# The causal mask of half the attention units moves from TensorE to VectorE

## The chip, the cores and the metric

The kernel runs on one core of a Trainium2 chip. The metric is device time in microseconds (us) of one execution; the time before is the median of three runs, 709.45 us (709.33 to 710.06). A difference of about 0.2% is what such a measurement can tell from none. The five engines of the core each work through their own instruction stream in order: PE (TensorE, matmuls), DVE (VectorE), ACT (ScalarE), POOL (GpSimd) and SP (SyncE, which here issues all DMAs). They meet only at semaphores.

## What is computed

Two layers on 16 sequences of 256 tokens with 128 channels. The first layer is a grouped-query attention with rotary embedding and causal mask beside a spiking feed-forward part; the second is an RWKV block beside a frequency-domain linear map.

```python
xn = _layernorm(x)
x = x + _L0_attn_ref(xn, Wq, Wk, Wv, Wo) + _L0_ffn_ref(xn, W_fc, W_proj)
xn = _layernorm(x)
x = x + _L1_attn_ref(xn, ...) + _L1_ffn_ref(xn, ...)

# in _L0_attn_ref: 16 query heads, 4 key/value heads, head size 64
scores = jnp.einsum('bkgqd,bkpd->bkgqp', qg, k) * scale
causal = jnp.tril(jnp.ones((s, s), dtype=bool))
scores = jnp.where(causal, scores, jnp.float32(-1e+30))
probs = jax.nn.softmax(scores, axis=-1)

# in _L1_attn_ref
rwkv = sr * _wkv(att_time_decay, att_time_first, k, v)
x = _lin(x, short_W) + _lin(rwkv, att_Wo)
```

## The kernel before

The 16 sequences are worked in 8 chunks of two (512 columns). A chunk has 24 attention *units*, 12 per sequence. Units 0 to 3 of a sequence are the first q tile (128 queries, which see 128 keys): four heads each, 4 x 128 = 512 score columns. Units 4 to 11 are the second q tile (128 queries, 256 keys): two heads each, 2 x 256 columns. Units 12 to 23 repeat this for the second sequence.

A unit goes through the engines like this. PE's `score` step works for two units at a time, into the two score banks `s_bank0` and `s_bank1` in PSUM (matmuls at L612, `k_rot`, `q_rot`). A last matmul of each unit, at L617, adds the causal mask to the diagonal blocks: `identb` times `maskb`, both bf16, 128x512 for a unit of the first tile and 128x256 for one of the second; it is this matmul that raises `s_done`. DVE's `score` step (L953, `negmax`) takes the row maxima out of the bank, ACT's `exps` (L793, `probs`) the exponentials and, with a second instruction, their sums (`den`); DVE inverts these (`rden`, L1010), POOL multiplies (L1171), PE turns the probabilities (L629, `t_bank`) and ACT copies them out (L809, `probsT`), PE weighs the values with them (L647, `o_bank`). A score bank is used again by the next pair of units, once `exps` has read it.

Around the units lie the steps of the other stages, each for some chunk near by: layer norm of the tokens (`x_tok`, L947, then a chain of small DVE operations), its transpose (PE L557, ACT L830 `xnT`, DVE L1019 `xnT_rest`, the low part of a split into two), the projections (PE L572 to L574: `wk`, `wq`, `wv`, and `wfc` for the feed-forward part, all of which need `xnT_rest`), rotary embedding (DVE L1027 and L1028, POOL L1178, then SP's DMAs into `q_rot` and `k_rot`), the output projection (PE L594, `o_T` x `wo`), and the RWKV block. The end of that block's recurrence is a chain on DVE: `quot` (L1095, L1097), its reciprocal in two halves (L1101, twice 256 columns), `num` (L1105) and `rwkv` (L1109). PE's step `x2` then adds two matmuls in one bank: `short` (L729), and `a_wo` x `rwkv` (L731), which waits for `rwkv_ready`.

What sets the order: tables of places. `LAGS` gives each engine's unit steps a distance from the unit's number, `EACH_SEQUENCE` and `EACH_CHUNK` give every other step a place in units, `HEAD` and `TAIL` other places at the start and the end; the steps of each engine are sorted by place and written out in that order. The program is then a start, the chunks 0 and 1, a rolled loop over chunks 2 to 6, chunk 7 and a tail. `WARM` counts groups of matmuls that compute nothing that is used (L564, in pairs, into a score bank); they stand at places in the head and the tail.

The score step of PE before, whose last three lines are the mask (`nk` is the unit's number of keys per head, `n` its heads):

```python
                for lane in range(2):
                    diag = heads(s_bank[(u + lane) % S_BUFS], n)[:, :, nk - P:nk]
                    mm(diag, identb[:], maskb[:].unsqueeze(1).broadcast_to([P, n, P]), start=False, stop=True,
                       skip_group_check=True).then_inc(s_done, 1)
```

Of the kernel before, what the change touches and what calls it, by code (L numbers as in the profile page):

```python
# [43 lines left out]
for b_ in range(NB):  # L44
    for t_ in range(2):
        for g_ in range(2):
# [23 lines left out]
    PE: {"weigh": (-3.31, 5.005, 5.005, 3.37), "score": (0.01, 0.01, 0.01, 0.01), "turn": (3.29, 2.54, 2.99, 2.72)},  # L70
    ACTS: {"exps": (-0.11, -0.8, 0.1, -0.82), "copy": (2.47, 1.68, 2.27, 2.41), "leave": (12.28, 4.51, 8.54, 3.28)},
    DVE: {"top": (-0.11, -1.06, 0.44, -0.55), "rden": (0.86, 0.82, 1.6, 0.84)},
    POOL: {"norm": (0.55, 1.01, 1.34, 0.85)},
# [3 lines left out]
    PE: {"xnT": 2.33, "rope0": 3.1, "rope1": 3.17, "rope2": 5.03, "V": 5.33, "rope3": 6.57, "fc0": 7.64,  # L77
          "rope4": 7.8, "fc1": 9.6, "y": 11.2},
    ACTS: {"lna": 1.19, "xnT": 1.62, "V": 5.63, "fc0": 6.47, "fc1": 8.88, "y": 10.65},
    DVE: {"ln": 0.14, "xnT": 2.18, "rope0": 3.64, "rope1": 4.08, "rope2": 5.93, "rope3": 6.8, "rope4": 8.38},  # L80
    POOL: {"ln": 0.2, "rope0": 3.6, "rope1": 5.72, "rope2": 5.92, "fc0": 7.38, "rope3": 8.22, "rope4": 8.27,
          "fc1": 9.4},
# [2 lines left out]
EACH_CHUNK = {
    PE: {"att0/0": 24.85, "att1/0": 24.98, "att0/1": 30.47, "att1/1": 31.35, "x1t": 32.26, "zhT": 36.54,
          "zT": 40.15, "k": 42.81, "v": 45.75, "r": 45.81, "my": 46.17, "x2": 51.65, "x2t": 52.84, "gT": 57.48,
          "kk0": 59.36, "kk1": 60.43, "kk2": 61.27, "gr": 61.95, "kk3": 62.7, "kv0": 64.75, "kv1": 65.06},
    ACTS: {"x1t": 31.65, "x1n": 35.43, "zhT": 36.28, "zT": 40.05, "v": 45.36, "wkv2": 45.67, "r": 46.7,
          "x2": 51.48, "x2t": 51.9, "x2n": 52.95, "gT": 58.09, "kk0": 59.26, "kk1": 59.72, "kk2": 61.46,  # L90
          "gr": 61.47, "kk3": 62.24},
    DVE: {"lif0": 12.31, "lif1": 16.8, "xadd": 17.71, "x1/0": 24.22, "x1/1": 32.04, "x1s": 33.01, "mix": 38.82,
          "wkv0": 44.32, "wkv1": 45.38, "my": 47.34, "wkv3": 47.57, "wkv4": 48.16, "wkv6": 48.54, "wkv5": 50.2,
          "wkv7": 50.31, "x2s": 53.27, "gmix": 59.4, "kv1": 65.06, "fin": 69.95},
    POOL: {"x1s": 34.02, "diff": 36.93, "wkv2": 47.29, "wkv4": 48.2, "x2s": 52.39, "fx": 54.28, "gT": 57.61,
          "kk0": 58.95, "kk1": 60.87, "kk2": 61.2, "kk3": 62.51},
    SP: {"cm": 0, "fin": 71.59},
}
HEAD = {
    PE: {"xnT/0": -9.72, "rope0/0": -9.1, "rope1/0": -5, "rope2/0": -4.04, "rope3/0": -3.05, "V/0": -3.04,  # L100
          "rope4/0": -2.98, "warm7": -2.34, "warm6": -1.96, "fc0/0": 0.97, "fc1/0": 1.59, "y/0": 4.01,
          "dft0": 7.11, "dft1": 9.87, "dft2": 10.21},
    ACTS: {"lna/0": -13.34, "xnT/0": -7.75, "V/0": -4.64, "fc0/0": 0.94, "fc1/0": 1.48, "y/0": 3.2, "dft0": 6.98,
          "dft1": 9.04, "dft2": 11.22},
    DVE: {"ln/0": -18.5, "cut0": -13.45, "xnT/0": -12, "cut1": -10.24, "rope0/0": -6.16, "rope1/0": -3.77,
          "rope2/0": -3.29, "rope3/0": -2.97, "cut2": -2.91, "rope4/0": -0.13, "cut3": -0.04},
    POOL: {"ln/0": -18.47, "rope0/0": -13.28, "rope1/0": -10.69, "rope2/0": -6.74, "rope3/0": -4.24,
          "rope4/0": 0.04, "fc0/0": 1.63, "fc1/0": 2.43},
    SP: {"load0": -12.81, "load1": 2.79, "load3": 4.74, "load4": 11.54, "load2": 17.12},
}  # L110
TAIL = {
    PE: {"x1t@0": 4.27, "x2": 4.48, "x2t": 5.54, "gT": 9.01, "x1t@1": 9.42, "warm0": 9.75, "zhT@0": 15.16,
# [7 lines left out]
    ACTS: {"x1t@0": 3.59, "x2": 4.66, "x2t": 4.86, "x1n@0": 5.53, "x2n": 6, "gT": 8.45, "zhT@0": 8.52,  # L120
# [1157 lines left out]
```

## Time and profile before

| | before |
|---|---|
| median of 3 runs | 709.45 us |
| profiled execution, its own time | 711.51 us |
| its span in the trace | 709.7 us |
| PE busy, share of the span | 657.7 us, 93% |
| DVE busy | 495.6 us, 70% |
| ACT busy | 504.7 us, 71% |
| POOL busy | 480.2 us, 68% |
| PE matmuls of the mask (L617) | 45.1 us busy, 192 instructions |
| DVE row maxima (L953) | 123.5 us busy, 192 instructions |

The profile is of one execution. Busy times of matmuls overlap each other, since they are pipelined: the distance from one start to the next says more of what one costs than its duration. A chunk of the loop takes 79.8 us, read as the distance between the same score step of two chunks. In the head (up to about 40 us) and the tail (from about 636 us) the engines wait for each other more than in between.

### The profile page before, as it was taken

What the parts mean: (1) busy time and instruction counts of PE and PEld (TensorE: products, weight loads), DVE (VectorE), ACT (ScalarE), POOL (GpSimd) and SP (SyncE); (2) the same over time, 40 slices, a digit from 0 to 9 for tenths busy, and PEclk for the clock granted to TensorE, in tenths of its full rate; (3) what the DMA queues carried; (4) which work ended last, traced back from release to release, by engine and by line L of the source; (5) the groups of instructions that cost most, each with busy time, mean ns of one, the idle gap of its engine ahead of it and who ended that gap; (6) DMA issues with size and microseconds to landing.
All of it is one profiled execution on the core that took longest, in us unless ns stands there. A gap on an engine that the chain in (4) does not pass through costs nothing. (4 is left out here: it accounts for less than half of the span.)

```text
span 709.7 us, 15072 instructions
## 1 busy us (share of the span) xinstructions
PE 657.7 (93%) x4328; PEld 459.8 (65%) x4328; DVE 495.6 (70%) x1211; ACT 504.7 (71%) x1619; POOL 480.2 (68%) x476
## 2 busy tenths in 40 slices
PE   4598999899999999999999999999999999997856
PEld 4476777667756777567756777567756777555444
DVE  6365655688658885778659885778658885675762
ACT  1378776877797777877797777877797777874422
POOL 3375847576887678686887678686787678645443
PEclk9799999999999999999999999999999999999979
DMA  4232312030211202020211202020211202000000
GB/s 129 79 90 72 98 42 65 9 79 19 53 31 41 72 17 64 8 79 24 52 30 40 70 18 63 9 80 22 53 29 41 70 21 56 2 16 0 1 15 15
DMA packets 35463, 31.50 MB, mean 44 GB/s; under 512 B 6112, under 2 KB 32480, under 8 KB 35424
## 3 DMA queue, kind: packets, MB, share of 16 engines
q1 hardware_dynamic: 35424, 31.03, 16.3%
q8 instruction: 18, 0.29, 0.2%
q14 instruction: 21, 0.17, 0.1%
HBM read 7.94 MB, written 2.10 MB: 14 GB/s over the span
## 5 line engine op out<-in xcount | busy, mean ns | idle before, releaser
L1171 POOL TENSOR_TENSOR probs<-probs,rden 128x512 f32<-128x512 f32 x192 | 205.8, 1078 | 104.6 <-DVE rden L1010 104.6
L793 ACT ACTIVATE probs<-s_bank,negmax 128x256 f32<-128x256 f32 (+1 forms) x512 | 208.5, 437 | 55.8 <-DVE negmax L953 55.8
L953 DVE TENSOR_REDUCE negmax<-s_bank 128x2 f32<-128x512 f32 (+1 forms) x192 | 123.5, 685 | 102.7 <-PE s_bank L617 102.6
L809 ACT ACTIVATE probsT<-t_bank 128x512 f32<-128x512 f32 x192 | 115.5, 627 | 18.6 <-PE t_bank L629 18.6
L612 PE MATMUL s_bank<-k_rot,q_rot 64*128 64x256 f32 (+1 forms) x1024 | 111.1, 347 | 14.0 <-ACT probs L793 7.9
L612 PEld LDWEIGHTS s_bank<-k_rot,q_rot 64*128 64x128 f32 x1024 | 76.9, 190 | 64.3 <-issue 50.3
L793 ACT ACTIVATION_READ_ACCUMULATOR probs<-s_bank,negmax 128x1 f32 x512 | 114.1, 223 | 0.0
L629 PE MATMUL t_bank<-ident,probs 128*128 128x128 f32 x768 | 111.7, 274 | 2.0 <-POOL probs L1171 2.0
L1178 POOL TENSOR_TENSOR direct<-direct,crossed 128x512 f32<-128x512 f32 x80 | 101.2, 1274 | 10.8 <-DVE crossed L1028 9.2
L629 PEld LDWEIGHTS t_bank<-ident,probs 128*128 128x128 f32 x768 | 88.9, 140 | 24.7 <-issue 19.2
L647 PE MATMUL o_bank<-probsT,v_sb 128*64 128x256 f32 (+1 forms) x640 | 104.6, 440 | 0.3
L1156 POOL TENSOR_TENSOR small<-small,m_half 128x2 f32<-128x2 f32 (+2 forms) x34 | 39.4, 1160 | 53.1 <-DVE small L940 49.9
L1027 DVE TENSOR_TENSOR direct<-w_bank,rot 128x512 f32<-128x512 f32 x80 | 54.1, 676 | 22.1 <-PE w_bank L574 21.3
L647 PEld LDWEIGHTS o_bank<-probsT,v_sb 128*64 128x64 f32 x640 | 37.7, 137 | 38.2 <-issue 23.8
L594 PE MATMUL w_bank<-o_T,wo 128*128 128x256 f32 x256 | 59.1, 379 | 0.0
L1028 DVE TENSOR_TENSOR crossed<-w_bank,rot 128x512 f32<-128x512 f32 x80 | 54.3, 679 | 0.0
L818 ACT ACTIVATE o_T<-o_bank 128x512 f32<-128x512 f32 x64 | 40.2, 629 | 17.0 <-PE o_bank L647 16.7
L594 PEld LDWEIGHTS w_bank<-o_T,wo 128*128 128x128 f32 x256 | 47.4, 190 | 6.5
L1218 POOL TENSOR_TENSOR hid<-hid 128x512 f32<-128x512 f32 (+1 forms) x36 | 34.7, 970 | 20.6 <-ACT hid L898 19.9
L617 PE MATMUL s_bank<-maskb,identb 128*128 128x256 bf16 (+1 forms) x192 | 45.1, 317 | 0.0
L1010 DVE RECIPROCAL rden<-den 128x2 f32<-128x2 f32 (+1 forms) x192 | 27.1, 157 | 24.1 <-ACT probs L793 22.4
L572 PE MATMUL w_bank<-xnT,wq_upper 128*128 128x256 f32 x128 | 43.1, 337 | 0.1
(157 smaller groups left out, 1235.0 us busy)
## 6 DMA issues: line engine op xcount, KB each, us to landing
q_rot<-direct SPq DMA_DIRECT2D x256, 64.0 KB, 2.0
k_rot<-direct SPq DMA_DIRECT2D x64, 64.0 KB, 2.0
x_tok<-in_x_rows SPq DMA_DIRECT2D x16, 128.0 KB, 2.6
x_cm<-in_x_cols SPq DMA_DIRECT2D x8, 256.0 KB, 3.1
out_cols<-fin SPq DMA_DIRECT2D x7, 256.0 KB, 2.1
o_T<-in_wq SPq DMA_DIRECT2D x1, 512.0 KB, 4.5
...
```

Of the source, the lines that this page charges most:

```text
L594: ins = mm(w[:, cols], lhsT[:, f, :], rhs[:, f, cols], start=(f == 0), stop=(f == n - 1))
L612: mm(s_bank[(u + lane) % S_BUFS][:, i * nk:(i + 1) * nk], q, k_rot[rows, G, b * S:b * S + nk], start=(i == 0), stop=False, skip_group_chec ...
L617: mm(diag, identb[:], maskb[:].unsqueeze(1).broadcast_to([P, n, P]), start=False, stop=True, skip_group_check=True).then_inc(s_done, 1)
L629: ins = tr(t_bank[u % T_BUFS][:, dst * P:(dst + 1) * P], probs[:, u % P_BUFS, src * P:(src + 1) * P], W["ident"][:])
L647: ins = mm(o_bank[lane * D:lane * D + D, at * P:at * P + n], v_sb[:, b * 2 + kt, head:head + D], probsT[:, (u - 1 + lane) % PT_BUFS, kt * ...
L793: ins = act_fn(p[:, i, :], s[:, i, :], ACT.Exp, bias=negmax[:, u % S_BUFS, i:i + 1], accum_out=den[:, u % P_BUFS, i:i + 1])
L809: act_fn(probsT[:, u % PT_BUFS, :], t_bank[u % T_BUFS][:], ACT.Copy).then_inc(pt_done, 1)
L953: nc.vector.tensor_reduce(negmax[:, u % S_BUFS, 0:n], heads(s_bank[u % S_BUFS], n), AX_X, ALU.max, negate=True).then_inc(negmax_done, 1)
L1027: tt(direct[i % NR][:], w, W["rot"][:, 0, :].unsqueeze(1).broadcast_to([P, 2, S]), ALU.mult).then_inc(rope_prod, 1)
L1028: tt(crossed[i % 2][:, ::-1, :], w, W["rot"][:, 1:3, :], ALU.mult).then_inc(rope_prod, 1)
L1171: tt(p, p, rden[:, u % P_BUFS, 0:n].unsqueeze(2).broadcast_to([P, n, 512 // n]), ALU.mult).then_inc(normed_p, 1)
L1178: tt(direct[i % NR][:], direct[i % NR][:], crossed[i % 2][:], ALU.add).then_inc(rope_done, 2)
```

## The change

The mask of the units of the first q tile is no longer a matmul. DVE adds it in the score bank, from the fp32 mask in SBUF, ahead of the row maxima, and waits for that addition by a semaphore of its own (`masked`). For these units `s_done` is raised by the last score matmul of each lane. The units of the second q tile keep their matmul. The tables of places are set anew throughout, and the counts in `WARM` differ. The core of the diff:

```diff
+BY_VECTOR = {0: True, 1: False}
...
-        s_done, negmax_done, exp_done = sem("s_done"), sem("negmax_done"), sem("exp_done")
+        s_done, masked, negmax_done, exp_done = sem("s_done"), sem("masked"), sem("negmax_done"), sem("exp_done")
...
-                        mm(s_bank[(u + lane) % S_BUFS][:, i * nk:(i + 1) * nk], q, k_rot[rows, G, b * S:b * S + nk], start=(i == 0),
-                           stop=False, skip_group_check=True)
-
-                for lane in range(2):
+                        ins = mm(s_bank[(u + lane) % S_BUFS][:, i * nk:(i + 1) * nk], q, k_rot[rows, G, b * S:b * S + nk],
+                                 start=(i == 0), stop=(i == n - 1 and BY_VECTOR[t]), skip_group_check=True)
+                        if i == n - 1 and BY_VECTOR[t]:
+                            ins.then_inc(s_done, 1)
+
+                for lane in range(0 if BY_VECTOR[t] else 2):
...
                 dve.wait_ge(s_done, it.count(chunk, NU, u + 1))
+                t = UNITS[u][1]
+                if BY_VECTOR[t]:
+                    diag = heads(s_bank[u % S_BUFS], n)[:, :, t * P:(t + 1) * P]
+                    tt(diag, diag, W["mask"][:].unsqueeze(1).broadcast_to([P, n, P]), ALU.add).then_inc(masked, 1)
+                    dve.wait_ge(masked, it.count(chunk, NU // 3, 4 * (u // HALF) + u % HALF % 4 + 1))
                 nc.vector.tensor_reduce(negmax[:, u % S_BUFS, 0:n], heads(s_bank[u % S_BUFS], n), AX_X, ALU.max, negate=True).then_inc(negmax_done, 1)
...
-WARM = {"warm0": 10, "warm1": 1, "warm2": 8, "warm3": 7, "warm4": 8, "warm5": 1, "warm6": 3, "warm7": 1}
+WARM = {"warm0": 2, "warm1": 1, "warm2": 7, "warm3": 1, "warm4": 4, "warm5": 2, "warm6": 1, "warm7": 16}
```

Of the tables two lines, as an example (DVE's row maxima, and PE's steps of a chunk from `v` on):

```diff
-    DVE: {"top": (-0.11, -1.06, 0.44, -0.55), "rden": (0.86, 0.82, 1.6, 0.84)},
+    DVE: {"top": (-0.08, -1.03, 0.47, -0.52), "rden": (0.88, 0.89, 1.69, 0.91)},
...
-          "zT": 40.15, "k": 42.81, "v": 45.75, "r": 45.81, "my": 46.17, "x2": 51.65, "x2t": 52.84, "gT": 57.48,
+          "zT": 39.94, "k": 42.8, "v": 45.29, "r": 45.86, "my": 46.05, "x2": 51.64, "x2t": 52.77, "gT": 57.73,
```

Where that moves instructions. First DVE in the loop, from the second pair of units of a chunk's first sequence on (`s_bank0` and `s_bank1` are its two banks), before:

```order
L1010 RECIPROCAL rden<-den 128x4
L952 REGISTER_ALU
L953 TENSOR_REDUCE negmax<-s_bank0 128x4
L952 REGISTER_ALU
L953 TENSOR_REDUCE negmax<-s_bank1 128x4
L915 REGISTER_ALU
L1016 ISA
L1019 TENSOR_TENSOR xnT_rest<-w_bank2,xnT 128x256
L1101 RECIPROCAL quot<-quot 128x256
L1105 SCALAR_TENSOR_TENSOR num<-tanh_r,num 128x512
L1106 REGISTER_ALU
L1109 SCALAR_TENSOR_TENSOR rwkv<-num,quot 128x512
```

and in the changed kernel, where line numbers are larger by 9 here:

```order
L956 REGISTER_ALU
L960 TENSOR_TENSOR s_bank0<-s_bank0,mask 128x512
L961 ISA
L962 TENSOR_REDUCE negmax<-s_bank0 128x4
L919 REGISTER_ALU
L1025 ISA
L1028 TENSOR_TENSOR xnT_rest<-w_bank2,xnT 128x256
L956 REGISTER_ALU
L960 TENSOR_TENSOR s_bank1<-s_bank1,mask 128x512
L961 REGISTER_ALU
L962 TENSOR_REDUCE negmax<-s_bank1 128x4
L1110 RECIPROCAL quot<-quot 128x256
```

Each maximum has its addition ahead of it; `xnT_rest` now stands between the two units instead of behind both; `num` and `rwkv` follow behind the reciprocal as before. For the pair of units before this one, ahead of the `x_tok` statistics, it is addition, maximum, addition, maximum.

Second, PE at the end of the same stretch of the loop, ahead of the score step of units 4 and 5, before:

```order
L572 MATMUL w_bank<-xnT,wq_upper 128x256
L573 MATMUL w_bank<-xnT,wq_rest 128x256
L574 MATMUL w_bank<-xnT_rest,wq_upper 128x256
L623 REGISTER_ALU
L629 MATMUL t_bank<-ident,probs 128x128 x8
L729 MATMUL w_bank<-xn1T,short 128x512
L731 MATMUL w_bank<-rwkv,a_wo 128x512
L313 REGISTER_ALU
```

and in the changed kernel:

```order
L574 MATMUL w_bank<-xnT,wq_upper 128x256
L575 MATMUL w_bank<-xnT,wq_rest 128x256
L576 MATMUL w_bank<-xnT_rest,wq_upper 128x256
L633 MATMUL t_bank<-ident,probs 128x128 x4
L733 MATMUL w_bank<-xn1T,short 128x512
L735 MATMUL w_bank<-rwkv,a_wo 128x512
L315 REGISTER_ALU
L614 MATMUL s_bank<-k_rot,q_rot 128x256 x4
```

The matmul on `rwkv` keeps its place ahead of that score step; of the eight transposes ahead of it, four have moved up between `wk` and `wq`.

Third, PE in the tail, around the first group of matmuls whose result is not used (L564, `s_bank<-ident`; each row counts pairs), before:

```order
L594 MATMUL w_bank<-o_T,wo 128x256 x8
L557 MATMUL w_bank<-ident,g_tok 128x128 x4
L557 MATMUL w_bank<-ident,x 128x128 x2
L564 MATMUL s_bank<-ident 128x128 x10
L557 MATMUL w_bank<-ident,zh_tok 128x128 x2
L557 MATMUL w_bank<-ident,z_tok 128x128 x2
```

and in the changed kernel:

```order
L596 MATMUL w_bank<-o_T,wo 128x256 x4
L566 MATMUL s_bank<-ident 128x128 x2
L596 MATMUL w_bank<-o_T,wo 128x256 x4
L559 MATMUL w_bank<-ident,g_tok 128x128 x4
L559 MATMUL w_bank<-ident,x 128x128 x2
L559 MATMUL w_bank<-ident,z_tok 128x128 x2
L559 MATMUL w_bank<-ident,zh_tok 128x128 x2
```

The group is smaller and stands ahead of the `g_tok` transposes rather than behind them.

## Rows read from the trace of the kernel before

**Rows 1.** Busy time by stretch: a chunk in mid-loop, and the end.

```profile
core 0: us, PE busy (x) PEld busy (x) DVE busy (x) ACT busy (x) POOL busy (x), PEclk, DMA share, GB/s
352.00:436.00 84.00, 82.83 (x565) 57.78 (x563) 63.40 (x161) 65.96 (x212) 62.39 (x61) 1.00 0.17 44
...
670.00:710.00 40.00, 26.00 (x113) 19.28 (x111) 19.88 (x52) 9.51 (x23) 14.60 (x23) 0.83 0.04 13
```

**Rows 2.** PE's timeline from a chunk's first score step on, loop.

```profile
start us, us, engine line op out<-in xcount [idle before <-releaser]
242.41 1.16 PE L612 MATMUL s_bank<-k_rot,q_rot 64*128 64x128 f32 x16
243.50 0.60 PE L617 MATMUL s_bank<-maskb,identb 128*128 128x512 bf16 x2
243.95 3.62 PE L594 MATMUL w_bank<-o_T,wo 128*128 128x256 f32 x16
...
250.47 0.60 PE L617 MATMUL s_bank<-maskb,identb 128*128 128x512 bf16 x2
250.92 0.38 PE L557 MATMUL w_bank<-ident,x_tok 128*128 128x128 f32 x2
...
252.57 0.39 PE L572 MATMUL w_bank<-xnT,wk_upper 128*128 128x256 f32 x1 [0.26 <-DVE xnT_rest L1019]
...
255.83 1.02 PE L731 MATMUL w_bank<-rwkv,a_wo 128*128 128x512 f32 x2
```

**Rows 3.** DVE's timeline over the same stretch.

```profile
243.93 1.29 DVE L953 TENSOR_REDUCE negmax<-s_bank 128x4 f32<-128x512 f32 x2 [0.58 <-PE s_bank L617]
245.14 0.47 DVE L947 BATCH_NORM_STATS2 stats<-x_tok 128x6 f32<-128x128 f32 x2
...
246.45 0.69 DVE L1095 TENSOR_TENSOR quot<-exps,b_pad 128x512 f32<-128x512 f32 x1
247.18 0.69 DVE L1097 TENSOR_TENSOR quot<-quot,exps 128x512 f32<-128x512 f32 x1
...
249.78 0.18 DVE L1010 RECIPROCAL rden<-den 128x4 f32<-128x4 f32 x2
250.90 1.29 DVE L953 TENSOR_REDUCE negmax<-s_bank 128x4 f32<-128x512 f32 x2 [0.94 <-PE s_bank L617]
252.11 0.41 DVE L1019 TENSOR_TENSOR xnT_rest<-w_bank,xnT 128x256 fp32r<-128x256 f32 x1
252.44 1.74 DVE L1101 RECIPROCAL quot<-quot 128x256 f32<-128x256 f32 x1
254.10 0.63 DVE L1105 SCALAR_TENSOR_TENSOR num<-tanh_r,num 128x512 f32<-128x512 f32 x1
254.76 0.69 DVE L1109 SCALAR_TENSOR_TENSOR rwkv<-num,quot 128x512 f32<-128x512 f32 x1
```

**Rows 4.** Groups by line and shape: busy us, mean ns of one, idle before.

```profile
L617 PE MATMUL s_bank<-maskb,identb 128*128 128x512 bf16 x64 | 20.0, 395 | 0.0
...
L1097 DVE TENSOR_TENSOR quot<-quot,exps 128x512 f32<-128x512 f32 x7 | 5.6, 795 | 0.2
```

**Rows 5.** PE's timeline around the second sequence's first units, loop.

```profile
280.26 1.02 PE L568 MATMUL w_bank<-gmixed,f_wk 128*128 128x512 f32 x2
...
288.93 1.16 PE L612 MATMUL s_bank<-k_rot,q_rot 64*128 64x128 f32 x16 [0.64 <-ACT probs L793]
...
290.85 0.44 PE L557 MATMUL w_bank<-ident,x_tok 128*128 128x128 f32 x2 [0.22 <-ACT x_tok L782]
```

**Rows 6.** ACT's timeline over that stretch.

```profile
281.32 0.60 ACT L898 ACTIVATE hid<-w_bank 128x512 f32<-128x512 f32 x1 [0.39 <-PE w_bank L568]
...
289.88 0.91 ACT L782 ACTIVATE x_tok<-x_tok,small 128x128 f32<-128x128 f32 x2
```

**Rows 7.** PE's timeline, the next chunk's first score step.

```profile
322.23 1.16 PE L612 MATMUL s_bank<-k_rot,q_rot 64*128 64x128 f32 x16
```

**Rows 8.** The head: PE's and POOL's timelines.

```profile
34.39 0.38 PE L572 MATMUL w_bank<-xnT,wk_upper 128*128 128x256 f32 x1 [0.99 <-DVE xnT_rest L1019]
...
34.94 1.04 POOL L1182 TENSOR_TENSOR hid<-hid 128x512 f32<-128x512 f32 x1
```

**Rows 9.** The chain of waits in the tail: start, us, what.

```profile
654.47 2.23 PE s_bank L564 x20
```

More of the change, by code:

```diff
@@ L69 @@
 LAGS = {
[L70 to L73 removed]
+    PE: {"weigh": (-3.31, 5.005, 5.005, 3.37), "score": (0.01, 0.01, 0.01, 0.01), "turn": (3.03, 2.34, 2.99, 2.75)},
+    ACTS: {"exps": (-0.3, -0.97, 0.04, -0.91), "copy": (2.49, 1.68, 2.27, 2.41), "leave": (13.75, 4.6, 10.35, 3.71)},
+    DVE: {"top": (-0.08, -1.03, 0.47, -0.52), "rden": (0.88, 0.89, 1.69, 0.91)},
+    POOL: {"norm": (0.82, 1.14, 1.35, 1.04)},
     SP: {},
@@ L76 @@
 EACH_SEQUENCE = {
[L77 to L81, printed above, removed]
+    PE: {"xnT": 2.33, "rope0": 2.98, "rope1": 3.23, "rope2": 5.21, "V": 5.56, "rope3": 6.46, "fc0": 7.69,
+          "rope4": 7.84, "fc1": 9.71, "y": 11.13},
@@ L82 @@
+    ACTS: {"lna": 1.22, "xnT": 1.69, "V": 5.86, "fc0": 6.45, "fc1": 8.22, "y": 10.44},
+    DVE: {"ln": 0.14, "xnT": 1.96, "rope0": 3.74, "rope1": 4.42, "rope2": 6.31, "rope3": 6.71, "rope4": 8.35},
+    POOL: {"ln": 0.47, "rope0": 3.49, "rope1": 6.12, "rope2": 6.8, "fc0": 7.77, "rope3": 8.11, "rope4": 8.31,
           "fc1": 9.4},
-    SP: {"ln": 0.07, "rope0": 1.77, "rope1": 4.54, "rope2": 5.33, "rope3": 7.71, "rope4": 8.26},
+    SP: {"ln": 0.54, "rope0": 1.71, "rope1": 4.54, "rope2": 5.36, "rope3": 7.53, "rope4": 8.28},
@@ L92 @@
[L92 to L97, printed above, removed]
+    PE: {"att0/0": 24.21, "att1/0": 25.28, "att0/1": 30.47, "att1/1": 31.35, "x1t": 32.52, "zhT": 37.16,
+          "zT": 39.94, "k": 42.8, "v": 45.29, "r": 45.86, "my": 46.05, "x2": 51.64, "x2t": 52.77, "gT": 57.73,
+          "kk0": 59.67, "kk1": 60.31, "kk2": 61.51, "gr": 61.65, "kk3": 62.76, "kv0": 64.82, "kv1": 64.89},
@@ L98 @@
+    POOL: {"x1s": 34.58, "diff": 37.8, "wkv2": 46.65, "wkv4": 48.71, "x2s": 52.27, "fx": 53.4, "gT": 57.43,
+          "kk0": 59.15, "kk1": 61.1, "kk2": 61.54, "kk3": 62.51},
+    SP: {"cm": 0, "fin": 71.44},
 }
 HEAD = {
[L100 to L109, printed above, removed]
+    PE: {"xnT/0": -17.79, "rope0/0": -6.94, "rope1/0": -4.93, "rope2/0": -4.38, "rope3/0": -3.21, "rope4/0": -3.05,
+          "V/0": -2.89, "warm7": -2.61, "warm6": -2.01, "fc0/0": -0.07, "fc1/0": 1.2, "y/0": 2.41, "dft0": 6.63,
+          "dft1": 9.71, "dft2": 10.29},
@@ new lines @@
+    ACTS: {"lna/0": -13.14, "xnT/0": -12.09, "V/0": -6.09, "fc0/0": -0.58, "fc1/0": 0.87, "y/0": 2.7, "dft0": 6.53,
+          "dft1": 8.88, "dft2": 11.08},
+    DVE: {"ln/0": -17.59, "cut0": -17.36, "xnT/0": -16.34, "cut1": -7.6, "rope0/0": -5.15, "rope1/0": -4.12,
+          "rope2/0": -3.53, "cut2": -3.32, "rope3/0": -3.26, "rope4/0": -2.87, "cut3": -0.84},
+    POOL: {"ln/0": -17.61, "rope0/0": -12.46, "rope1/0": -11.11, "rope2/0": -6.76, "rope3/0": -4.81,
+          "rope4/0": -0.06, "fc0/0": 1.85, "fc1/0": 2.12},
@@ L110 @@
+    SP: {"load0": -12.76, "load1": 2.79, "load3": 4.74, "load4": 11.54, "load2": 17.25},
 }
 TAIL = {
[L112 removed]
[7 rows of a table removed]
[L120 removed]
[6 rows of a table removed]
[L127 removed]
[5 rows of a table removed]
[L133 removed]
[4 rows of a table removed]
```

19 lines of the change are left out of this document (11 added, 8 removed), and 44 rows, old and new, of the table TAIL.

## The prediction

> **What bounds the kernel now.** I read the busy times by stretch first [rows 1]. In a chunk of the loop PE is busy 82.83 of 84 us at a granted clock of 1.00; DVE has 20 us to spare, ACT 18. That seems to say that PE is the bound and that every matmul taken away is time won. It is only nearly so. The distance between the same score step of two chunks is 322.23 - 242.41 = 79.82 us [rows 2, 7], and PE stands still for something in each of the two stretches in which the first-tile units are scored: 0.26 us for DVE's `xnT_rest` ahead of `wk` in the first sequence's stretch [rows 2], 0.64 and 0.22 us for ACT in the second's [rows 5]. A short wait of PE means that another engine's chain is as long as PE's there. So the timelines of those two stretches decide, not the mean over a chunk.
>
> First stretch, DVE [rows 3]. Follow the starts. From the first maxima at 243.93 to the `rden` that ends at 249.96 it has no break; it then idles 0.94 us for the second pair of units, starts their maxima at 250.90 and has no break again to the end of `rwkv` at 254.76 + 0.69 = 255.45. PE uses `rwkv` at 255.83 [rows 2]. The slack is 0.38 us, on a chain that is in series with the score step from its start.
>
> Second stretch, ACT [rows 6]. From 281.32, when it has the product of the `f_wk` matmul of 280.26 [rows 5], it works through eight kinds of steps without a break to `x_tok` at 289.88, which PE awaits at 290.85. PE has 0.86 us of waits in it.
>
> **What the change removes from PE.** The pair of mask matmuls of two first-tile units takes 243.95 - 243.50 = 0.45 us from its start to the next step's, and the same at 250.47 [rows 2]; their mean duration of 395 ns [rows 4] overlaps. A chunk has four such pairs, the kernel 32: 1.76 to 1.80 us a chunk, some 14.2 us in all if all of it lay on the path. The 128 matmuls of the second tile stay.
>
> **What it adds to DVE.** An addition over 128x512 for each of the 64 units, and a wait for it. No row shows DVE writing a score bank. The nearest for a 512-wide two-input operation whose successor waits for it is `quot`: 247.18 - 246.45 = 0.73 us from start to start [rows 3]. Its lower neighbour is a maximum that nothing on DVE waits for: two in 245.14 - 243.93 = 1.21 us, so 0.605 each [rows 3]. The upper one is the 0.795 us mean duration of the second `quot` operation [rows 4]. I take 0.73, since addition and maximum are such a dependent pair, and keep 0.605 and 0.80 as ends. An addition below 0.605 is excluded by its reading as many columns as the maximum does. In all 64 x 0.73 = 47 us, 5.8 a chunk: DVE's 63.4 of 84 us would allow that, if it fell where DVE is idle.
>
> The Trainium skill, "VectorE: DVE Perf Modes", section "The DRAIN you can't avoid", says that a semaphore after every DVE operation costs nothing beyond a semaphore after the last. The rows differ by 0.12 us between the waiting pair and the one that doesn't wait [rows 3], if the two kinds of operation are otherwise alike. By the page the addition would cost 0.605, and the stretch below would lose 0.81 instead of 1.31 us.
>
> **First stretch, step by step, from PE's score step at 242.41.** Without the mask, the bank is ready when its score matmuls end, 242.41 + 1.16 = 243.57 [rows 2]; DVE began 0.03 to 0.04 after the first mask's end (243.50 + 0.395; started 243.93), so the addition starts at about 243.61, 0.32 earlier than the maximum did. Two additions, 1.46 us, stand ahead of the `x_tok` statistics: everything to the `rden` now is 1.14 later, ending at 251.10. The second pair's bank is ready by 250.90 - 0.45 - 0.32, about 250.1, so the idle 0.94 is gone and DVE has no break. Addition 251.10, maximum 251.83, `xnT_rest` 252.44, addition 252.77, maximum 253.50, reciprocal 254.10 (it was 252.44), `num` 255.76, `rwkv` 256.42 to 257.11. PE can start on `rwkv` at about 257.14 instead of 255.83: **1.31 us later**, where the removal alone would have made it 0.9 earlier. `xnT_rest` ends about 0.33 later than before, so PE waits there for about 1.2 us and at `a_wo` for about 1.0. The order of the instructions offers PE nothing to fill these: between score step and `a_wo` stand the same matmuls, and `a_wo` has kept its place ahead of the next score step. POOL and SP get no new work in it; ACT's exponentials move by about 0.4 to 1.1 us, less than PE.
>
> With 0.605 an addition the delay is 0.81, with 0.80 it is 1.6. Six chunks, 2 to 7, have this stretch with `rwkv` in it: 6 x 1.31 = +7.9 us (4.9 to 9.6).
>
> **Second stretch.** PE loses the two mask pairs, 0.9 us, between 280.26 and 290.85, but the end is set by ACT's chain from the `f_wk` product of 280.26, which is as long as before. ACT's steps are partly exchanged among themselves (`zh_tok` and `z_tok` ahead of a `probsT`), with the same sum. What was matmul becomes wait: 0, with 0.2 a chunk either way. The additions there delay DVE by under 1 us, which its later idle time covers (it has 20 us of it in 84 [rows 1]); if it didn't, the rope products would be late for q tiles, at most that 1 us.
>
> **Rest of the loop** (79.8 less 13.4 and 10.6, about 56 us): the waits named above, 0.26 + 0.64 + 0.22 = 1.12 us, are nearly all that PE is short of in a chunk (84 - 82.83 = 1.17 [rows 1]), so here it is PE's own matmuls, which stay: 0.
>
> **Head, chunks 0 and 1.** The first `wk` (34.39) waited for `xnT_rest` [rows 8]. Now the feed-forward projection stands ahead of it, which needs both `hid` products of POOL; the second starts at 34.94 - 1.0 now that they follow each other without a norm between, and ends at about 35.0. So `wk` comes some 0.7 later net of the projection's own time, which is no longer spent behind it. Chunk 1's first stretch has no `rwkv` yet and may win 0.6; the second-sequence stretches of chunks 0 and 1 wait for ACT as above, 0 to +0.4. Sum +0.3 (-1.5 to +1.5).
>
> **Tail.** The unused matmuls at 654.47 lie on the chain of waits for 2.23 us, 20 of them, 0.11 each [rows 9]. Four remain, and they stand elsewhere: -2. Against it stands that in the last 40 us the mean granted clock is 0.83 [rows 1], so the lower level of the two is met there, and matmuls that keep PE active become fewer. Range -4 to +2.
>
> **Sum** against the profiled execution's span of 709.7: +7.9 + 0 + 0.3 - 2 = +6.2. That execution took 711.51 us by its own clock, 2.06 above the median; the difference belongs to that execution, so I add the 6.2 to the median 709.45 and get 715.65, rounded **715.5 us**.
>
> **The rivals.**
> (a) *PE is the bound throughout.* The 14.2 us come off whole, with -2 in the tail: about 693 to 697. For it: 98.6% busy in the loop. Against it: the waits of rows 2 and 5 exist, so neither stretch is PE's own. Half a way there: the order in front of `rwkv` has some slack I don't see (`rwkv` not needed as early, DVE's small operations shorter when there is no idle), so that the first stretch keeps PE's 0.9 in part, -0.3 to -0.5 for each of eight, and the tail gives 1 to 4: 701 to 706. Together 0.22, of which the whole gain 0.06.
> (b) *Nothing in sum.* The addition costs 0.605 or less in the first stretch and the tail and chunk 1 give 4 us: 6 x 0.81 - 4.6, about 709.7 (708 to 710.9). For it: the page's rule and the 2.23 us of rows 9. Against it: the 0.12 between the two pairs. 0.10.
> (c) *Forecast, slower:* DVE's chain to `rwkv` is the bound of the first stretch, 711 to 718. 0.55.
> (d) *More than that.* The addition in the bank costs 0.8 or more, or the maxima that wait on it start later by a semaphore's way, and the banks come free later for the next score step; the tail's clock falls. 718 to 723. 0.13.
>
> **How the numbers follow.** Faster by over 0.2% (about what a measurement of this kernel can tell from no change): 0.22. Within 0.2%: 0.10. Slower: 0.68. The likeliest case has its own range of 711 to 718. The range for 8 in 10 takes in (b), the nearer half of the half-way case in (a) and most of (d): 704 to 720, which leaves out about 0.14 below and 0.04 above.
>
> **What would show it.** In the trace of the changed kernel: the distance between the same score steps of two chunks, 81.1 us (79.8 before); in the first stretch no idle of DVE between the first addition and `rwkv`, and PE waiting for DVE ahead of `wk` and at `a_wo`, about 1 us each; start to start of an addition and its maximum 0.73; in the second stretch PE's waits for ACT longer by 0.9 and the same 10.6 us from the first `f_wk` matmul to the `x_tok` transposes; DVE's busy time up by about 45 us; the tail's unused matmuls off the chain. The forecast is wrong if `rwkv` is ready before PE asks for it: then a period under 79 us, and rival (a).

## The result and the profile after

The changed kernel takes **759.15 us** (median of four runs, 758.91 to 760.29) against 709.43 us: a ratio of 1.0699 [1.0683, 1.0715], 49.7 us slower. The prediction was 715.5 (704 to 720). The sign was right and the size was not: some 50 us were to be found where 6 were forecast. (The 64 additions are those of a third of the 192 units; by the columns of the mask matmuls they are half, and that is the half the title speaks of.)

The profiled run after has a span of 757.4 us (own time 759.22), 47.7 more than before; the execution traced before was itself 2.06 us above its median, so distances between the two traces come out smaller than the 49.7 by that much. Its page, busy times and one of the DMA queues (packets, MB, share):

```profile
span 757.4 us, 15033 instructions
...
PE 666.4 (88%) x4254; PEld 461.0 (61%) x4254; DVE 538.7 (71%) x1275; ACT 507.7 (67%) x1619; POOL 477.8 (63%) x476
...
q14 instruction: 41, 0.34, 0.2%
```

DVE's busy time rose by 43.1 us (495.6 before), as the 64 additions at 691 ns would have it. PE runs 74 matmuls fewer and yet is busy for longer, and its share fell from 93% to 88%: it waits, and for a time runs slower. The last line is easily read over. The queue named "instruction" moves program code, DVE's among it, as the runs with empty DVE instructions below show; it was `q14 instruction: 21, 0.17, 0.1%` before: 20 packets more.

The distance between equal score steps places the loss. A loop chunk was 79.82 us long. In the changed kernel chunk 2 takes 253.45 - 170.66 = 82.79 us and chunk 3, 340.51 - 253.45 = 87.06; chunks 3 to 6 are alike. PE in chunk 3's first stretch (columns as in [rows 2]):

```profile
253.45 1.16 PE L614 MATMUL s_bank<-k_rot,q_rot 64*128 64x128 f32 x16
...
260.08 1.16 PE L614 MATMUL s_bank<-k_rot,q_rot 64*128 64x128 f32 x16
...
265.46 0.68 PE L559 MATMUL w_bank<-ident,x_tok 128*128 128x128 f32 x2 [4.22 <-ACT x_tok L786]
...
272.48 1.02 PE L735 MATMUL w_bank<-rwkv,a_wo 128*128 128x512 f32 x2
```

From the first score step to `a_wo` it is 19.03 us, where it was 255.83 - 242.41 = 13.42 [rows 2]. PE waits 4.22 us ahead of the `x_tok` transposes, a place where it did not wait at all before. The cause stands on DVE (to be read beside [rows 3]):

```profile
254.64 0.70 DVE L960 TENSOR_TENSOR s_bank<-s_bank,mask 128x512 f32<-128x512 f32 x1 [0.26 <-PE s_bank L614]
255.38 0.69 DVE L962 TENSOR_REDUCE negmax<-s_bank 128x4 f32<-128x512 f32 x1
255.98 0.69 DVE L960 TENSOR_TENSOR s_bank<-s_bank,mask 128x512 f32<-128x512 f32 x1
256.71 0.69 DVE L962 TENSOR_REDUCE negmax<-s_bank 128x4 f32<-128x512 f32 x1
...
259.73 0.49 DVE L951 BATCH_NORM_STATS2 stats<-x_tok 128x6 f32<-128x128 f32 x2 [2.33 <-issue]
260.33 0.15 DVE L932 TENSOR_TENSOR small<-stats 128x2 f32<-128x2 f32 x1
...
262.19 0.16 DVE L936 TENSOR_TENSOR small<-stats 128x2 f32<-128x2 f32 x1 [1.70 <-issue]
```

The two additions and maxima are exactly as predicted. Then DVE stands still for 2.33 and 1.70 us, and what ended it is "issue": it waited for nothing that the profile can name. That word alone proves nothing: it can also stand for a wait that the profile failed to name, as one in the tail will show. What runs meanwhile, in the transfers of 256 to 266 us (40 slices of 0.25 us):

```profile
GB/s 0 0 0 0 0 0 0 33 0 0 0 0 0 0 0 0 33 0 0 0 0 0 0 0 0 0 0 33 0 0 0 0 0 0 0 0 0 0 0 0
DMA packets 3, 0.02 MB, mean 2 GB/s; under 512 B 0, under 2 KB 0, under 8 KB 0
q14 instruction: 3, 0.02, 0.8%
```

Three packets of 8 KB on the instruction queue, at 257.81, 260.23 and 262.79; before, this queue moves nothing between 220 and 572 us. They come again at each of the four returns to the loop's start. PE's clock falls too (busy time by stretch, columns as in [rows 1]): from the wait's last 1.7 us on it was granted 0.51 for 7 us, so 1.2 GHz for nearly all of it, and 2.4 GHz (1.00) on either side.

```profile
256.90:263.75 6.85, 4.34 (x37) 3.20 (x35) 2.70 (x12) 2.60 (x14) 0.71 (x1) 1.00 0.01 4
263.75:270.75 7.00, 5.24 (x23) 3.71 (x24) 6.93 (x11) 4.58 (x20) 6.20 (x7) 0.51 0.00 0
270.75:286.00 15.25, 15.25 (x102) 11.77 (x101) 11.42 (x33) 11.27 (x34) 11.12 (x11) 1.00 0.10 26
```

The second stretch, in chunk 2 (answers to [rows 5]):

```profile
209.84 1.02 PE L570 MATMUL w_bank<-gmixed,f_wk 128*128 128x512 f32 x2
...
218.62 1.16 PE L614 MATMUL s_bank<-k_rot,q_rot 64*128 64x128 f32 x16 [0.21 <-ACT probs L797]
...
220.53 0.44 PE L559 MATMUL w_bank<-ident,x_tok 128*128 128x128 f32 x2 [0.75 <-ACT x_tok L786]
...
223.75 0.36 PE L574 MATMUL w_bank<-xnT,wk_upper 128*128 128x256 f32 x1 [0.59 <-ACT gate L907]
...
228.53 3.70 PE L596 MATMUL w_bank<-hid,f_wv 128*128 128x512 f32 x8 [0.44 <-DVE crossed L1037]
```

`f_wk` to `x_tok` is 10.69 us, where it was 10.59: as predicted, though the waits named for ACT in it grew from 0.86 to 1.17 us only, not by 0.9. The two last waits are new and stand behind the stretch that the prediction looked at.

From such distances the 47.7 us divide like this (the terms are rounded, and add up to 47.9):

| place | predicted | measured, us |
|---|---|---|
| head and chunk 0, up to chunk 1's first score step | +0.3 with chunk 1 | +7.4 |
| chunk 1 | in the above | +0.7 |
| DVE's stalls at 4 returns to the loop's start (4 x 4.27) | none | +17.1 |
| first stretch, chunks 2 to 6 (1.33 each) and 7 (1.19) | +7.9 | +7.9 |
| second stretch, chunks 2 to 6 (1.63 to 1.70 each) and 7 (0.87) | 0 | +9.2 |
| tail | -2 | +5.6 |

The 4.27 is what the score steps of chunks 3 to 6 lost around the stall beyond what chunk 2 lost there, the low clock included. One by one it is 4.27, 4.29, 4.15 and 4.35 us, and DVE stood still for 4.03, 4.08, 3.88 and 4.13. PE was granted 0.84 over the 22 us from the score step on in chunks 3 and 5 and 0.92 in chunks 4 and 6, which the loss does not show.

The tail has an idle time of the same look, on the chain of waits:

```profile
711.29 0.40 DVE exps L1087 x2
711.69 2.90 issue
714.59 0.19 DVE b_pad L1096
```

It is not the same kind. In the kernel's text `b_pad` waits for a product that POOL makes of ACT's exponentials (it lies in the buffer `gap_s`), and ACT has two other steps ahead of these, the last of them `gate`:

```profile
712.15 0.60 ACT L907 ACTIVATE gate<-w_bank 128x512 f32<-128x512 f32 x1
712.63 1.07 ACT L885 ACTIVATE exps<-exps 128x1024 f32<-128x1024 f32 x1
713.78 0.72 POOL L1204 TENSOR_TENSOR gap_s<-exps,v_sb 128x256 f32<-128x256 f32 x1 [4.33 <-ACT exps L885]
```

POOL ends at 714.50, and `b_pad` starts at 714.59. In the kernel before, whose `TAIL` has `gate` behind the exponentials, the same wait is 0.80 us. It is 2.90 again in the runs shifted and places_alone below, whose code lies elsewhere: here the places are the cause, and the name of the releaser is missing from the profile.

### The profile page after: what moved, and what is told of

Its sections match the earlier page's. It is cut to its first block and busy times, and to the rows that moved or that the text cites. A ratio compares the mean times of both kernels' runs of the same rounds, so it can differ in the third digit from the quotient of the medians.

```text
span 757.4 us, 15033 instructions
## 1 busy us (share of the span) xinstructions
PE 666.4 (88%) x4254; PEld 461.0 (61%) x4254; DVE 538.7 (71%) x1275; ACT 507.7 (67%) x1619; POOL 477.8 (63%) x476
## 5 line engine op out<-in xcount | busy, mean ns | idle before, releaser
L1180 POOL TENSOR_TENSOR probs<-probs,rden 128x512 f32<-128x512 f32 x192 | 202.4, 1062 | 114.9 <-DVE rden L1019 114.8
L962 DVE TENSOR_REDUCE negmax<-s_bank 128x2 f32<-128x512 f32 (+1 forms) x192 | 126.6, 687 | 54.2 <-PE s_bank L621 51.8
L633 PE MATMUL t_bank<-ident,probs 128*128 128x128 f32 x768 | 117.9, 278 | 7.9 <-POOL probs L1180 5.9
L633 PEld LDWEIGHTS t_bank<-ident,probs 128*128 128x128 f32 x768 | 90.8, 142 | 38.5 <-issue 21.9
L651 PE MATMUL o_bank<-probsT,v_sb 128*64 128x256 f32 (+1 forms) x640 | 109.0, 456 | 0.7 <-ACT probsT L813 0.4
L797 ACT ACTIVATION_READ_ACCUMULATOR probs<-s_bank,negmax 128x1 f32 x512 | 109.5, 214 | 0.0
L960 DVE TENSOR_TENSOR s_bank<-s_bank,mask 128x512 f32<-128x512 f32 x64 | 44.2, 691 | 34.0 <-PE s_bank L614 34.0
L596 PE MATMUL w_bank<-o_T,wo 128*128 128x256 f32 x256 | 62.5, 388 | 0.0
L822 ACT ACTIVATE o_T<-o_bank 128x512 f32<-128x512 f32 x64 | 38.5, 602 | 21.0 <-PE o_bank L651 20.9
L570 PE MATMUL w_bank<-gmixed,f_wk 128*128 128x512 f32 (+1 forms) x72 | 37.5, 620 | 4.0 <-DVE gmixed L1126 4.0
```

The lines of the kernel that those rows point to most:

```text
L570: mm(w[:, cols], lhsT, rhs[:, cols], start=True, stop=True).then_inc(full, 1)
L596: ins = mm(w[:, cols], lhsT[:, f, :], rhs[:, f, cols], start=(f == 0), stop=(f == n - 1))
L633: ins = tr(t_bank[u % T_BUFS][:, dst * P:(dst + 1) * P], probs[:, u % P_BUFS, src * P:(src + 1) * P], W["ident"][:])
L651: ins = mm(o_bank[lane * D:lane * D + D, at * P:at * P + n], v_sb[:, b * 2 + kt, head:head + D], probsT[:, (u - 1 + lane) % PT_BUFS, kt * ...
L797: ins = act_fn(p[:, i, :], s[:, i, :], ACT.Exp, bias=negmax[:, u % S_BUFS, i:i + 1], accum_out=den[:, u % P_BUFS, i:i + 1])
L962: nc.vector.tensor_reduce(negmax[:, u % S_BUFS, 0:n], heads(s_bank[u % S_BUFS], n), AX_X, ALU.max, negate=True).then_inc(negmax_done, 1)
```

## The experiments

The theory: the change makes DVE's code longer (in the count of the program, 294 instructions ahead of the loop became 312, and 260 in the loop became 276, eight additions and a register instruction for each), so that the loop reaches over one block more of code, and each return to its start waits for code. The rivals: that the additions or their waits cost this time themselves, or that the new places do. An instruction that does nothing (`engine_nop`) on DVE moves the code and does no work, so it tells them apart.

**shifted**: the changed kernel with 24 empty instructions once, in chunk 0.

```diff
+                if it.kind == "start" and u == 0:
+                    for _ in range(24):
+                        dve.engine_nop()
                 t = UNITS[u][1]
```

> The changed kernel with 24 empty DVE instructions (they touch no data) ahead of the first maxima, where DVE waits for PE anyway. They move the place of DVE's loop in its instruction stream and nothing else. Theory A, code loading: in the changed kernel DVE stands still at each of the loop's four back branches (2.3 to 2.6 and 1.6 to 1.7 us, no releaser), while blocks of 8 KB arrive on the queue for instructions, because the loop's code lies across one block too many; the shift puts it into one fewer, the stalls go, a chunk takes 82.8 us instead of 87.1 (82.79 is what the one chunk without a stall took), and the time falls by 4 x 4.3 = 17 us to about 742. Rival B, the waits for the new additions at the loop's seam: the shift changes nothing, 759. Rival C, DVE's loop is too long wherever it lies: 759 too, with blocks still loaded in each chunk.

743.07 us, 1.0452 [1.0406, 1.0498]; 24 instructions more make it 16 us faster than the changed kernel. The page has `q14 instruction: 21, 0.17, 0.1%` again, and DVE in chunk 3 no stall:

```profile
257.31 0.69 DVE L965 TENSOR_REDUCE negmax<-s_bank 128x4 f32<-128x512 f32 x1
257.92 0.48 DVE L951 BATCH_NORM_STATS2 stats<-x_tok 128x6 f32<-128x128 f32 x2
...
258.58 0.15 DVE L936 TENSOR_TENSOR small<-stats 128x2 f32<-128x2 f32 x1
```

This is also the first clean look at the predicted waits, on PE in the same chunk:

```profile
264.44 0.38 PE L574 MATMUL w_bank<-xnT,wk_upper 128*128 128x256 f32 x1 [1.15 <-DVE xnT_rest L1031]
...
268.71 1.12 PE L735 MATMUL w_bank<-rwkv,a_wo 128*128 128x512 f32 x2 [0.51 <-DVE rwkv L1121]
```

**longer**: the converse, the kernel before with empty instructions in the units of the first q tile and nothing else, so that its loop is as long as the changed one's.

```diff
+                if UNITS[u][1] == 0:
+                    for _ in range(2 if it.kind == "middle" else 1):
+                        dve.engine_nop()
```

> The kernel before, with empty DVE instructions ahead of the maxima of the first-tile units: one for each unit outside of the loop, two for each in the loop, as many instructions as the change adds to DVE, with no work in them and no wait. Masks stay on TensorE. Theory A, code loading: the loop's code lies as in the changed kernel, DVE stalls some 4 us at each of the four back branches, and the time rises by about 17 us to 726 (at least 722). Rival B, the waits for the additions make the stall: 709.5 to 711, no DVE idle time without a releaser. Rival C as theory A here.

727.55, 1.0257 [1.021, 1.0303]: +17.6 us without an addition or a moved step, with 41 packets and DVE's stalls. In its trace the stretches behind two returns lose 3.0 and 3.1 us, with a granted clock of 1.00, and those behind the other two 4.3 each, with 0.94 over 28 us, while DVE stands still for 3.5 to 3.6 in all four: here the low clock goes with some 1.2 us more. DVE in its loop:

```profile
247.43 0.49 DVE L947 BATCH_NORM_STATS2 stats<-x_tok 128x6 f32<-128x128 f32 x2 [1.96 <-issue]
...
249.73 0.16 DVE L932 TENSOR_TENSOR small<-stats 128x2 f32<-128x2 f32 x1 [1.54 <-issue]
```

**offset22, offset40**: the loop of the kernel before untouched, 22 or 40 empty instructions ahead of it (the diff of shifted with that number). If the count costs, 40 cost more than 22; if the position of the code does, the greater number can be free.

> The kernel before with 22 empty DVE instructions ahead of the first maxima and none in the loop, which is as long as before. In the traces of the two kernels that stall, DVE stops after 6 of the loop's instructions, so the loop's start lies some 6 ahead of the end of a block of 8 KB (128 instructions of 64 bytes); in the kernel before it lies 18 earlier, 24 ahead. Its 260 to 263 instructions end in the third block then, and in a fourth with 22 more ahead of them. Theory A in the form that the position decides: DVE stalls at the four back branches again, and the time rises by 14 to 18 us to 724 to 728. Rival I, the number of instructions in the loop decides: 709.5 to 711.

> The same with 40 empty instructions. The loop's start moves past the block's end, so its code ends in the third block again: no stall, 709.5 to 711, by theory A and by rival I alike. If a longer start is what makes the 22 slow, it is slow too, 724 or more.

offset22: 731.66, 1.0325 [1.0291, 1.036]. offset40: 710.08, 0.9996 [0.9985, 1.0007], against 710.22 in the same runs. So position decides. DVE in the loop of offset22, whose page again has 41 packets where offset40 has 21:

```profile
243.06 1.29 DVE L956 TENSOR_REDUCE negmax<-s_bank 128x4 f32<-128x512 f32 x2 [0.60 <-PE s_bank L617]
247.23 0.30 DVE L947 BATCH_NORM_STATS2 stats<-x_tok 128x6 f32<-128x128 f32 x1 [2.87 <-issue]
...
249.44 0.29 DVE L947 BATCH_NORM_STATS2 stats<-x_tok 128x6 f32<-128x128 f32 x1 [1.92 <-issue]
```

The price, 21 us, was above the expected one; why these stalls are longer than those of longer stays open.

**own_places**: the changed kernel's operations with the places and `WARM` of before. **own_places_shifted**: the same with 24 empty instructions as in shifted. They were to give the additions' own price.

> The masks of the first tile on DVE as in the change, but all tables of places and the unused matmuls as in the kernel before. Theory A with the prediction's first stretch: code loading 17 us (as many DVE instructions as in the changed kernel), 6 x 1.3 us for DVE's chain to rwkv, the head, the ScalarE order and the tail as before: about 734 (730 to 738). What the tables did is then the rest of the 49.7 us, some 25 us. Rival D, the tables are harmless and the additions make it all: 755 to 760. Rival E, the tables make it all: 709 to 718.

> The run before this one (masks of the first tile on DVE, places of the kernel before) with 24 empty DVE instructions ahead of the first maxima. Theory A with the prediction's first stretch: the stalls at the back branches go, what is left is DVE's chain to rwkv, 6 x 1.3 = 8 us, less what the stretches without rwkv win: 714 to 718, a chunk of 81.1 us. Rival F, the additions cost nothing without code loading and PE keeps what it lost in matmuls: 696 to 707. Rival D: 755.

758.18, 1.067 [1.0627, 1.0713], and 733.82, 1.0373 [1.0295, 1.0452]. Both missed what theory A gave; the first lies in the range of rival D, by which the additions make it all, the second in no range. The 24 empty instructions are worth 24 us here, and without the stalls the additions alone still cost 24, of which the trace has 5.3 up to chunk 1's first score step and 2.2 in chunk 1. In the chunks of the loop, what is left is not the 1.3 us a chunk of the changed places, since with the places of before `xnT_rest` stands behind both additions:

```profile
508.93 0.58 PE L574 MATMUL w_bank<-xnT,wk_upper 128*128 128x256 f32 x1 [2.48 <-DVE xnT_rest L1031]
```

In some chunks PE's clock falls behind that wait (0.83 granted from 500 to 520 us), and they lose up to 4.4 us instead of 1.6. In the second stretch this kernel loses only 0.05: the additions cost nothing there.

**places_alone**: all the new places and `WARM`, but the mask by TensorE for all units.

```diff
-BY_VECTOR = {0: True, 1: False}
+BY_VECTOR = {0: False, 1: False}
```

> All tables of places and the unused matmuls of the changed kernel, but the masks of both tiles on TensorE as before: no additions on DVE, as many DVE instructions as before. Theory A (code loading, 17 us; DVE's chain to rwkv, 8 us; the rest is the new places): no DVE stalls at the back branches; the head loses some 5 us by the feed-forward projection ahead of wk, the second stretch of each chunk some 1.3 by ScalarE's gate behind four exponentials, the tail 5 to 7; 725 to 731. Rival G, the new places only cost anything together with the additions: 708 to 712.

731.06, 1.029 [1.0268, 1.0312]: the places alone cost 21 us. The first stretch is as long as before (+0.03), the second +1.64 a chunk: that loss and the tail's (+6.7) come from the places, not from the mask. The head's comes from both: up to chunk 1's first score step it is +4.4 here, +5.3 in own_places_shifted, which has the mask on DVE and the places of before, and +6.3 to +7.8 in the changed kernel and the runs that keep its head. The two causes do not simply add up: 21 us by the places, 24 by the additions, and 33 in shifted, which has both.

**shifted_gate**, **shifted_head**, **shifted_tail**: shifted with one of these three mended. ACT's `gate` (`"gr"`) goes back ahead of the exponentials; the head's feed-forward projection (`"y/0"`) goes back behind `wk`; `TAIL` and the counts `warm0` to `warm5` become those of before.

```diff
-          "gr": 61.87, "kk3": 62.23},
+          "gr": 61.6, "kk3": 62.23},
...
-    PE: ... "y/0": 2.41, ...
+    PE: ... "y/0": 4.015, ...
-    ACTS: ... "y/0": 2.7, ...
+    ACTS: ... "y/0": 3.2, ...
```

> The shifted changed kernel with one place altered: ScalarE's gate step stands ahead of xnT and the exponentials again, as in the kernel before. If the wait of PE ahead of wk in the second stretch (0.6 us, for gate, whose bank wk takes over) is what the new places cost there, the interval from the score step of units 14 and 15 to that of units 16 and 17 loses its 1.28 us in each chunk from 2 on, and the time falls by 7 to 8 from the shifted kernel's 743 to about 735.5. If that interval is set by the additions (a later xnT_rest), it keeps its length: 743.

> The shifted changed kernel with the first feed-forward projection in the head behind the score step of units 4 and 5 again (TensorE and ScalarE), as in the kernel before. If its place is what the head loses, the interval from the first chunk's units 2 to its units 4 falls from 13.2 us to about 8 (6.4 in the kernel before, 9.3 with the additions at the places of before), and the time by some 5, to 738. If the additions make it: 743.

> The shifted changed kernel with the places of the tail, and the unused matmuls in it, from the kernel before. If the tail's new places cost what the traces say (from chunk 7's last score step to the end 7.1 us more than before in the shifted kernel, 1.2 less with the places of before), the time falls by 7 to 8 to about 735.5. The prediction's view was that the tail wins 2 by its fewer unused matmuls: then taking the old places back would raise the time to 745.

737.94, 740.18 and 736.51, against shifted's 743.07. The tail gives 6.6, as expected. The gate gives 5.1, less than expected: the interval that the expectation names keeps its length and the next one becomes 0.7 shorter, since a part of the wait returns ahead of the same bank's next user:

```profile
471.61 0.63 PE L559 MATMUL w_bank<-ident,z_tok 128*128 128x128 f32 x4 [0.71 <-ACT hid L902]
```

The head gives 2.9, of 7.4, with runs that still overlap shifted's (739.32 to 742.27 against 741.27 to 744.33); in the traces the first four pairs of chunk 0 lose 2.1 us where they lost 4.8.

**mended**: all three, and `zT` at its place of before. **mended_late**: with `"x2"` besides moved from 51.64 to 52.015, behind the next score step, so that PE has work while `rwkv` is made.

> The shifted changed kernel with five groups of places taken back to those of before: ScalarE's gate ahead of the exponentials, TensorE's z_tok transposes behind the score step of units 16 and 17 (in the run with gate alone PE's wait had moved to them), the head's feed-forward projection, the tail's places and its unused matmuls. If the new places are what the second stretches, head and tail lost, the sum of what was measured apart, 5.1 + 2.9 + 6.6 us, and some 0.85 a chunk more by z_tok, comes off the shifted kernel's 743: 722 to 725. Left are DVE's chain to rwkv, 6 x 1.33 = 8 us, and 5 or so of the head and the first chunk. Rival, the additions cost in the second stretch too: 728 or more.

> The run before this one with TensorE's step on rwkv (short, a_wo) behind the score step of units 4 and 5 instead of ahead of it, in all chunks. If rwkv at the end of DVE's chain is what holds PE in the first stretch, PE has a score step (1.3 us) to do while it waits: from units 2 to units 6 a chunk takes about 1 us less than in the run before, and the time falls by some 5 to 6, to 717 to 720. If PE's other wait in that stretch, for xnT_rest ahead of wk, decides: within 1 us of the run before.

730.57, 1.028 [1.0255, 1.0305], and 731.76, 1.0299 [1.0272, 1.0326]: both missed, by 6 and 12 us from the near end of their ranges; mended lies where the rival named there, the additions, would have it, though own_places_shifted, with 0.05 in the second stretch, speaks against that rival. In its trace 0.9 a chunk of the second stretch, 4 us of the head and 3 of the tail remain. The 3 of the tail are not in mended_late (-0.4), which has the same places there: PE was granted 0.94 from 640 to 700 us in mended and 0.99 to 1.00 in mended_late. In mended_late the interval with `a_wo` wins 0.77 and the next one loses 2.76, as the wait goes on to ACT:

```profile
426.67 0.38 PE L574 MATMUL w_bank<-xnT,wk_upper 128*128 128x256 f32 x1 [1.15 <-DVE xnT_rest L1031]
...
433.57 0.65 PE L559 MATMUL w_bank<-ident,x_sb 128*128 128x128 f32 x4 [0.84 <-ACT x_sb L890]
```

**fewer_unused**: the kernel before with `warm0` at 2 instead of 10, the removal that the prediction credited with 2 us.

> The kernel before with the first group of unused matmuls in the tail at 2 pairs instead of 10, at its old place, and nothing else. The prediction's term for the tail: 20 matmuls of 0.11 us lie on the chain of waits, 4 remain, so the time falls by 1.8 us to about 707.6 (706.5 to 708.5). Rival H, they keep TensorE's clock up for what follows: without them a further stretch after 655 us runs at the lower level of 1.2 GHz, and the time rises, 710 to 714.

710.23, 0.9995 [0.998, 1.0011]: nothing. The group is gone from the chain of waits, and the chain now runs over other engines that end as late, `g_pad` on ACT, `diff` on POOL and `gmixed` on DVE:

```profile
654.22 0.79 ACT g_pad L890
655.07 1.05 POOL diff L1214
```

**second_tile**, **some_second**: places of before, with the mask on VectorE where DVE's next steps are not awaited: for all units of the second tile, or for units 4 to 7 and 20 to 23 alone (`BY_VECTOR` then lists units). Both have empty instructions (10, 20) so that the loop's code does not cross.

```diff
+BY_VECTOR = (4, 5, 6, 7, 20, 21, 22, 23)
```

> The other half of the masks on DVE: places of the kernel before, the first tile's units masked by TensorE, the second tile's 128 units (128 x 2 x 128 elements each) by DVE, with 10 empty instructions so that the loop's code lies well. Nearly all of those units are scored where PE is the bound and DVE has idle time. The second-tile pair costs PE 258.08 - 257.85 = 0.23 us, eight pairs a chunk, 1.84. If PE's matmuls are time there, a chunk takes 78 to 78.8 us instead of 79.8 and the kernel 697 to 703. If DVE's additions (16 a chunk, about 0.45 each, 7 us) make maxima and exponentials late for the next score step, no gain or a loss: 709 to 720.

> Of the run with the second tile's masks on DVE, only those units whose intervals became shorter there (4 to 7 and 20 to 23: 0.13 to 0.18 us for a pair), without those ahead of the intervals that became longer (8 to 11 by 0.63, 16 to 19 by 0.28); places of before, 20 empty instructions so that the loop's code lies well. If a mask matmul on PE is time where PE is the bound and DVE's next steps have slack, 0.6 us a chunk comes off, 704 to 707. If the additions make DVE late for what follows, as in that run: 709 to 712.

second_tile: 713.68, 1.005 [1.0031, 1.0069], the second of the two cases expected. A chunk of the loop is as long as before, and the loss lies in the head and behind the loop. Most pairs win 0.13 to 0.18 us, but one loses 0.63, where `gmixed` is late behind the additions:

```profile
441.96 1.12 PE L570 MATMUL w_bank<-gmixed,f_wk 128*128 128x512 f32 x2 [0.48 <-DVE gmixed L1129]
```

some_second leaves such pairs alone: **707.87, 0.9965 [0.9947, 0.9982]**, and its chunk takes 320.05 - 240.82 = 79.23 us, 0.6 less as expected, though the whole came out just above the 704 to 707. It is the one version here that is faster than both kernels.

## Why the prediction was wrong, by its own steps

**What it adds to DVE, the step that failed first.** The additions were costed as engine time, and by that measure the step holds: from an addition's start to its maximum's it takes 255.38 - 254.64 = 0.74 us (0.73 taken), and the maximum to the next operation 0.60. But the step counted durations and not instructions. The 18 more ahead of the loop and 16 more in it moved the loop across a boundary of its code. shifted takes the stalls away without touching the work (-16 us), longer and offset22 bring them into the kernel before without any work (+18, +21), and offset40 shows that it is position and not number. This is a third of the whole loss.

The Trainium skill, "Runtime: NRT & Kernel Launch", section "Instruction fetch mechanics", says that a taken branch to a target outside the window of code at hand forces a fetch before execution goes on. The stalls right behind the loop's branch (2.33 us) and the three packets beside them agree. It also speaks of 16 KiB blocks, 512 instructions held in all. Here the measurement decides: the packets of this queue are 8 KB, and the loops of 260 and 276 instructions, both shorter than 512, differ. As an estimate, with 128 instructions a block (that page's 32 KiB for 512, and 8 KB a packet) the loop of before would lie in three blocks and the changed one in four; the second stall comes 6 instructions into the changed loop and 2 into that of offset22, which starts four instructions later (22 more ahead of it against 18). That picture is inferred; the runs show what position does, not how it is held.

**First stretch: right in its chain and its sum.** +1.31 a chunk was predicted and +1.33 measured, +7.9 in sum; DVE has no break from its second pair to `rwkv`, and PE waits at `wk` (1.15, predicted 1.2) and at `a_wo` (0.51, predicted 1.0). The second wait is half of what was foretold because PE's other work between the two took longer: from `wk` to `a_wo`, without the wait, 268.71 - 264.44 - 0.51 = 3.76 us in shifted against 255.83 - 252.57 = 3.26 [rows 2]. The rule of the Trainium skill, "VectorE: DVE Perf Modes", section "The DRAIN you can't avoid", that a semaphore after each operation costs nothing extra, does not hold here: an addition with the wait takes 0.74, a two-input operation of the same width without it (`direct`, then `crossed`, in shifted) 269.23 - 268.66 = 0.57, and the measurement decides.

**"Second stretch: 0, exchanged among themselves, with the same sum": failed,** +9.2. The 10.59 us to `x_tok` did stay (10.69). But a sum of ACT's steps says nothing of their order: `gate` now comes behind the exponentials and frees its bank later, and `wk`, which takes that bank, waits 0.59 for it. The step also looked no further than `x_tok`, and the loss lies behind it. places_alone (+1.64) and own_places_shifted (+0.05) show that the places did it; shifted_gate, that the gate is part of it.

**Head, +0.3: failed,** +7.4. The projection moved ahead of `wk` needs POOL's second `hid`; PE was expected to be 0.7 late. In the trace `wk` comes at 39.23 instead of 34.39 [rows 8], behind the projection:

```profile
33.92 0.69 PE L559 MATMUL w_bank<-ident,x_tok 128*128 128x128 f32 x2 [3.26 <-ACT x_tok L786]
...
36.04 3.75 PE L596 MATMUL w_bank<-hid,wproj 128*128 128x256 f32 x8 [1.43 <-issue]
...
39.23 0.78 PE L574 MATMUL w_bank<-xnT,wk_upper 128*128 128x256 f32 x1
```

The projection holds PE for 39.23 - 36.04 = 3.19 us ahead of `wk`; at its old place it took 39.71 - 38.17 = 1.54. PE was granted 0.50 from 36 to 41 us, and 1.00 before. That its price would double was not in the sum. Putting the projection back returned 2.9. The additions, too, have a price in the head, which the sum put at nothing: in own_places_shifted, with the places of before, `wk` waits 2.60 us for `xnT_rest` behind two additions and their maxima, and the head loses 5.3.

**Tail, -2: failed,** +5.6. Its places and counts cost 6.6 (shifted_tail), with DVE's wait of 2.90 (0.80 before) for exponentials behind `gate` among it, and the credit of 2 for the unused matmuls was not there (fewer_unused). The prediction had named the lower clock in the tail as what stands against it: the last 43 us have a mean granted clock of 0.76 (0.83 in the last 40 before, [rows 1]):

```profile
715.00:758.00 43.00, 24.91 (x93) 17.29 (x91) 21.47 (x56) 9.40 (x23) 14.69 (x23) 0.76 0.04 13
```

**The rivals.** That PE is the bound throughout (a) fell: 74 matmuls less and no gain in any line of the table. "More than that" (d) had the sign and half of a cause, the clock in the tail, and ended at 723. None had code in it.

Open: how the 4 us of the head that mended keeps divide between additions and clock, why the stalls of offset22 are longer, and how the 16 to 24 us of the stalls divide exactly into idle time and slow clock.
